# Masking two PSUM banks per ScalarE instruction in an eight-core masked-adjacency GNN kernel

## The diff under test

`mask_group` now covers two neighbouring PSUM banks in one instruction (`PAIR`, 8 column tiles of 112, an access pattern of 2 x 448), and there are two such pairs. `LAG` becomes 2 pairs, and `MASKED`, the number of masked buffers, 3 pairs. `turn_moving` writes its 112 columns as two 56-column halves behind column 448 of the two banks of a pair, so that it needs no bank of its own. `turn_own` and its copies move to the end. All positions that were counted in groups of 4 tiles are now counted in pairs.

```diff
@@ -70,11 +70,13 @@
     SLOTS = 3
     NODE_SLOTS = 4
     EARLY_STRIPS = 7
-    GROUPS = TILES // SIDE
-    GROUP = SIDE * G
-    MASKED = 6
-    MOVE = 7
-    LAG = 3
+    BANKFUL = 4
+    PAIR = 2 * BANKFUL
+    GROUPS = TILES // PAIR
+    GROUP = PAIR * G
+    MASKED = 3
+    MOVE = 3
+    LAG = 2
     HALVES = 2
     HALF = N // HALVES
     PIECES = 4
@@ -170,6 +172,9 @@
 
 
         own_mask_ps = [psum[:, 2 * k * BANK:2 * k * BANK + OWN] for k in range(2)]
+        pair_ps = [psum[:, 2 * k * BANK:2 * (k + 1) * BANK].rearrange("p (b n) -> p b n", n=BANK) for k in range(2)]
+        group_ps = [pair[:, :, 0:BANKFUL * G] for pair in pair_ps]
+        moving_ps = [pair[:, :, BANKFUL * G:BANKFUL * G + G // 2] for pair in pair_ps]
         own_sums = [bank(4)[:, 0:3 * (F + 1)].rearrange("p (a n) -> p a n", n=F + 1),
                     bank(5)[:, 0:2 * (F + 1)].rearrange("p (a n) -> p a n", n=F + 1)]
         turn_ps = [bank(k) for k in range(4)]
@@ -269,29 +274,13 @@
 
 
 
-        uses = [("moving", 0)]
-        for n in range(LISTED * GROUPS):
-            g, q = divmod(n, GROUPS)
-            if q == MOVE and g + 1 < LISTED:
-                uses.append(("moving", g + 1))
-            if q == 6 and g in (1, 2):
-                uses.append(("own_turn", g - 1))
-            uses.append(("group", n))
-
-        def bank_of(kind, k):
-            return turn_ps[uses.index((kind, k)) % len(turn_ps)]
-
-        def wait_bank(eng, kind, k):
-
-            at = uses.index((kind, k)) - len(turn_ps)
-            if at < 0:
-                eng.wait_ge(own_masked, TILES)
-                return
-            kind, k = uses[at]
-            if kind == "group":
-                eng.wait_ge(masked_ready, k + 1)
-            else:
-                eng.wait_ge({"moving": moving_ready, "own_turn": own_copied}[kind], k + 1)
+        def moving_at(g):
+
+            return moving_ps[((g - 1) * GROUPS + MOVE) % 2]
+
+        def banks_done(half):
+
+            return -(-half * TILES // (HALVES * BANKFUL))
 
         half_rows = adj_rows.rearrange("r (h n) -> (r h) n", h=HALVES)
 
@@ -417,26 +406,33 @@
 
                     pe.wait_ge(node_in[g % NODE_SLOTS], 16 * (g // NODE_SLOTS + 1))
                     pe.wait_ge(slots_marked, NODE_SLOTS)
-                    wait_bank(pe, "moving", g)
-                    nc.tensor.transpose(bank_of("moving", g)[:, 0:G], node[0:G, g % NODE_SLOTS, 0:P],
-                                        ident[0:G, 0:G]).then_inc(moving_turned, 1)
+                    if g == 0:
+                        pe.wait_ge(own_masked, TILES)
+                    for k in range(2):
+                        last = nc.tensor.matmul(moving_at(g)[:, k, :], node[0:G, g % NODE_SLOTS, 0:P],
+                                                ident[0:G, k * G // 2:(k + 1) * G // 2], start=True, stop=True)
+                    last.then_inc(moving_turned, 1)
 
                 def turn(n):
 
                     g, q = divmod(n, GROUPS)
+                    if n >= 2:
+                        pe.wait_ge(masked_ready, n - 1)
                     if q == 0:
                         pe.wait_ge(moving_ready, g + 1)
-                    h = q * HALVES // GROUPS
-                    if q * HALVES % GROUPS == 0:
-                        wait_raw(pe, g, h)
-                    wait_bank(pe, "group", n)
-                    for b in range(SIDE):
-                        j = q * SIDE + b
+                    for b in range(PAIR):
+                        j = q * PAIR + b
+                        h = j * HALVES // TILES
+                        if j * HALVES % TILES == 0:
+                            wait_raw(pe, g, h)
                         m = min(P, (h + 1) * HALF - j * ROWS)
-                        last = nc.tensor.matmul(bank_of("group", n)[0:m, b * G:(b + 1) * G],
+                        last = nc.tensor.matmul(group_ps[n % 2][0:m, b // BANKFUL, b % BANKFUL * G:(b % BANKFUL + 1) * G],
                                                 raw16[:, g % SLOTS, j * ROWS:j * ROWS + m], moving[:, g % 2, :],
                                                 start=True, stop=True)
-                    last.then_inc(turned, 1)
+                        if b % BANKFUL == BANKFUL - 1:
+                            last.then_inc(turned, 1)
+                    if q == MOVE and g + 1 < LISTED:
+                        turn_moving(g + 1)
 
                 def add_up(n):
                     g, q = divmod(n, GROUPS)
@@ -469,37 +465,35 @@
                 def turn_own(r):
 
                     pe.wait_ge(own_rectified, 1)
-                    wait_bank(pe, "own_turn", r)
                     for a in range(3 * r, min(OWN_TILES, 3 * r + 3)):
-                        last = nc.tensor.transpose(bank_of("own_turn", r)[:, a % 3 * ROWS:(a % 3 + 1) * ROWS], scaled[0:ROWS, a, :],
+                        last = nc.tensor.transpose(turn_ps[2 + r][:, a % 3 * ROWS:(a % 3 + 1) * ROWS], scaled[0:ROWS, a, :],
                                                    ident[0:ROWS, 0:ROWS])
                     last.then_inc(own_turned, 1)
 
-                emit = {"moving": turn_moving, "group": turn, "own_turn": turn_own}
-                emitted = 0
+                turn_moving(0)
                 for n in range(-LAG, LISTED * GROUPS):
 
-                    while emitted < len(uses) and n + LAG < LISTED * GROUPS and emitted <= uses.index(("group", n + LAG)):
-                        kind, k = uses[emitted]
-                        emit[kind](k)
-                        emitted += 1
+                    if n + LAG < LISTED * GROUPS:
+                        turn(n + LAG)
                     if n < 0:
                         continue
                     g, q = divmod(n, GROUPS)
                     add_up(n)
-                    if g == 1 and q == 2:
+                    if g == 1 and q == 1:
                         list_part(1)
-                    if g == 2 and q == 1:
+                    if g == 2 and q == 0:
 
                         pe.wait_ge(own_split, 1)
                         pe.wait_ge(list_ready, len(PARTS))
                         for a in range(OWN_TILES):
                             support(ROWS, a, at_keep16[:, a, :], a == 0, False)
-                    if g > 1 and q == 2:
+                    if g > 1 and q == 1:
                         support_tile(g - 2)
+                pe.wait_ge(masked_ready, LISTED * GROUPS)
+                for r in range(2):
+                    turn_own(r)
                 support_tile(LISTED - 2)
 
-                pe.wait_ge(masked_ready, LISTED * GROUPS)
                 pe.wait_ge(x1_ready, LISTED - 1)
                 pe.wait_ge(own_copied, 2)
                 pe.wait_ge(w_loaded, 32)
@@ -562,14 +556,16 @@
                     act.wait_ge(moving_turned, g + 1)
                     if g >= 2:
 
-                        act.wait_ge(turned, (g - 1) * GROUPS)
-                    nc.scalar.activation(moving[:, g % 2, :], bank_of("moving", g)[:, 0:G], ACT.Copy).then_inc(moving_ready, 1)
+                        act.wait_ge(turned, (g - 1) * TILES // BANKFUL)
+                    nc.scalar.activation(moving[:, g % 2, :].rearrange("p (k n) -> p k n", k=2), moving_at(g),
+                                         ACT.Copy).then_inc(moving_ready, 1)
 
                 def mask_group(n):
-                    act.wait_ge(turned, n + 1)
+                    act.wait_ge(turned, (n + 1) * PAIR // BANKFUL)
                     if n >= MASKED:
                         act.wait_ge(summed, n - MASKED + 1)
-                    nc.scalar.activation(masked[0:ROWS, n % MASKED, 0:GROUP], bank_of("group", n)[0:ROWS, 0:GROUP],
+                    nc.scalar.activation(masked[0:ROWS, n % MASKED, 0:GROUP].rearrange("p (k n) -> p k n", k=2),
+                                         group_ps[n % 2][0:ROWS],
                                          ACT.Relu, bias=minus_one[0:ROWS], saturate=False).then_inc(masked_ready, 1)
 
                 def root_tile(g):
@@ -607,20 +603,19 @@
                         if q == MOVE and g + 1 < LISTED:
                             copy_moving(g + 1)
                         mask_group(g * GROUPS + q)
-                        if g == 0 and q == 1:
+                        if g == 0 and q == 0:
                             root_own()
-                        if g == 0 and q == 8:
+                        if g == 0 and q == 3:
                             rectify_own()
-                        if q == 6 and g > 0:
+                        if q == 2 and g > 0:
                             root_tile(g - 1)
-                        if q == 9 and g > 0:
+                        if q == 4 and g > 0:
                             rectify_tile(g - 1)
-                        if g in (1, 2) and q == 6:
-                            r = g - 1
-                            tiles = slice(3 * r * ROWS, min(OWN_TILES, 3 * r + 3) * ROWS)
-                            act.wait_ge(own_turned, r + 1)
```

(9 more changed lines are left out.)

## The program it belongs to

```python
def reference(x, adj, h0, y, weight, bias):       # x 5000x128, adj 5000x5000 of 0/1, y one-hot 5000x16
    h = max(layernorm(x), 0)
    a = adj * (y @ y.T)                           # neighbours with the same label
    a = a / max(sum(abs(a), axis=1), 1e-12)
    x = x + 0.9 * (a @ h) + 0.1 * h0              # layer 0
    h = max(layernorm(x), 0)
    out = relu(concatenate([h, adj @ h], axis=1) @ weight + bias)
    return x + out                                # layer 1
```

## Where the time went without the edit

| | before |
|---|---|
| median of 3 runs | 264.85 us (263.48 to 264.95) |
| profiled execution, its own time | 265.54 us |
| its span on the slowest core (core 4) | 263.8 us (cores 255.8 to 263.8) |
| TensorE busy | 200.8 us, 76% |
| VectorE busy | 192.9 us, 73% |
| ScalarE busy | 162.5 us, 62% |
| GpSimd busy | 143.7 us, 54% |
| chain that ended last | PE 28%, DMA 25%, DVE 22%, POOL 13% |
| ScalarE masks `L572` | 170 of 125x448, mean 634 ns |

### Profiler output for the unedited kernel

How to read it: one execution, slowest core, us unless ns; L and a number is a source line. 1 busy time by engine, 2 the same in 40 slices (tenths; PEclk the granted TensorE clock), 3 DMA queues, 4 the chain that set the end, 5 groups by cost and what they waited for, 6 DMA issues and landing times.

```text
span 263.8 us, 5609 instructions; the slowest of 8 cores (255.8 to 263.8 us)
## 1 busy us (share of the span) xinstructions
PE 200.8 (76%) x2076; PEld 159.9 (61%) x2076; DVE 192.9 (73%) x502; ACT 162.5 (62%) x311; POOL 143.7 (54%) x153
## 2 busy tenths in 40 slices
PE   1954492978996789997679689876988888889830
PEld 0310272756895677785568578765876766768530
DVE  3079999797467999789377678898498858516891
ACT  2062856856903958597479479876877857858200
POOL 7000539689881487579476477767567747110100
PEclk9985589599979999999799799999799979979955
DMA  6999999969999977899999999999999999600010
GB/s 171 265 315 324 304 331 317 338 209 288 218 279 308 318 323 245 240 259 265 341 314 308 310 315 285 316 328 302 313 344 312 306 347 301 179 3 2 0 50 6
DMA packets 8768, 67.92 MB, mean 257 GB/s; under 512 B 1089, under 2 KB 1346, under 8 KB 3330
## 3 DMA queue, kind: packets, MB, share of 16 engines
q0 software_dynamic: 6256, 50.35, 61.7%
q1 hardware_dynamic: 2482, 17.18, 20.6%
HBM read 67.20 MB, written 0.33 MB: 256 GB/s over the span
## 4 chain that ended last, share of the span: by engine, by line
PE 28%; DMA 25%; DVE 22%; POOL 13%; issue 9%; SPq 1%; POOLq 0%; ACT 0%; DVEq 0%; ACTq 0%
DMA x_all<-node_rows,index 16%; PE psum L452 10%; DMA ring<-at_own 8%; PE psum L362 7%; DVE junk L762 6%; POOL raw L969 5%; PE psum L436 4%; DVE masked_own L688 4%; POOL x_all L978 3%; PE psum L351 3%; POOL x L989 3%; DVE stats L665 2%; PE psum L460 2%; DVE row_hot L717 2%; POOL second L997 1%
## 5 line engine op out<-in xcount | busy, mean ns | idle before, releaser
L452 PE MATMUL psum<-first,masked 125*128 125x257 f16 x680 | 110.0, 286 | 3.7 <-ACT masked L572 3.7
L572 ACT ACTIVATE masked<-psum,minus_one 125x448 fp8e4<-125x448 f32 x170 | 100.2, 634 | 19.6 <-PE psum L436 18.6
L762 DVE SCALAR_TENSOR_TENSOR junk<-raw 112x1250 fp8e4<-112x1250 f32 x68 | 101.2, 1504 | 3.8 <-ACT junk L549 3.8
L452 PEld LDWEIGHTS psum<-first,masked 125*128 125x128 fp8e4 x680 | 61.7, 103 | 10.7 <-ACT masked L572 4.2
L436 PE MATMUL psum<-moving,raw 128*128 128x112 bf16 (+1 forms) x680 | 64.2, 219 | 2.1 <-ACT ring L622 1.7
L436 PEld LDWEIGHTS psum<-moving,raw 128*128 128x128 bf16 (+1 forms) x680 | 53.9, 105 | 9.9 <-ACT ring L622 2.3
L969 POOL DMA_INDIRECT raw<-adj_rows,half_index x34 | 41.7, 1227 | 18.9 <-issue 14.2
L978 POOL DMA_INDIRECT x_all<-node_rows,index x17 | 28.3, 1662 | 12.5 <-PE psum L436 10.6
L362 PE MATMUL psum<-first,masked_own 125*128 125x128 f16 (+1 forms) x400 | 31.8, 238 | 3.5 <-POOL first L946 3.0
L351 PE MATMUL psum<-raw 96*128 96x512 bf16 (+1 forms) x80 | 21.1, 354 | 15.9 <-DVE masked_own L688 15.9
L362 PEld LDWEIGHTS psum<-first,masked_own 125*128 125x128 fp8e4 x400 | 28.0, 108 | 7.8 <-issue 5.4
(11 more groups left out here) (129 smaller groups left out, 215.4 us busy)
## 6 DMA issues: line engine op xcount, KB each, us to landing
ring<-at_own SPq DMA_DIRECT2D x5, 1562.5 KB, 23.3
raw<-at_own SPq DMA_DIRECT2D x2, 1562.5 KB, 37.8
x_all<-x_nodes SPq DMA_DIRECT2D x4, 640.0 KB, 27.4
at_keep<-at_own SPq DMA_DIRECT2D x1, 1562.5 KB, 11.5
raw<-y_t SPq DMA_DIRECT2D x1, 625.0 KB, 5.7
raw<-adj_rows,half_index POOLq DMA_INDIRECT x34
x<-h_own SPq DMA_DIRECT2D x1, 320.0 KB, 37.8
ring<-y_nodes SPq DMA_DIRECT2D x1, 320.0 KB, 11.9
```

The costliest lines, as they stand in the source:

```text
L452: last = nc.tensor.matmul(sum_ps[g % 2][:, 0:SUM], masked[0:ROWS, n % MASKED, b * G:b * G + P], first[0:ROWS, j, :], start=j == 0, stop=j ...
L572: nc.scalar.activation(masked[0:ROWS, n % MASKED, 0:GROUP], bank_of("group", n)[0:ROWS, 0:GROUP], ACT.Relu, bias=minus_one[0:ROWS], satura ...
L762: nc.vector.scalar_tensor_tensor(out=junk[0:G, k % 2 * PART:(k % 2 + 1) * PART], in0=entries, scalar=1.0, in1=entries, op0=ALU.is_equal, o ...
```

## Timing with the edit

The kernel now needs 4.6% more time.

The changed kernel takes 1.0461 times the time of the kernel before, with a 95% interval of 1.0334 to 1.0588. The profile is of the execution of 279.28 us, with a span of 275.1 us on core 1. Times in us of the experiments are medians of all executions, so they don't divide exactly to the ratios beside them.

What follows compares the result with a forecast made beforehand. The prediction took the DMA engines and the wait for node rows, not ScalarE, as the bound. Gaps +2, end +2, start +0.6 and masks -0.5 gave about +4 us, so 269 us, range 263.5 to 277.

Steps and rivals of the forecast that it cites:

- Bound by DMA, not by ScalarE: From 180 to 220 us: DMA engines always busy, ScalarE 14.4 of 20 us; shorter masks bring at most 0.5 us.
- One gather under way instead of two: Listed tiles: the next node gather waits for the support now placed after turn_moving(g+1), so only one can be under way.
- Latency falling from 10.5 to about 6 us as the queue drains: Node gathers: 10.5 us plus some 3 us exceeds a tile's 9.5 us, so the backlog drains and latency falls to about 6.
- Gaps in the DMA of 2 us in all: Streaming of the tiles: small gaps in the DMA, 0 to 0.3 us a tile, adding 2 us in all.
- The end, 2 us: After the last node row lands: 72 column tiles left to add instead of 64, and a support besides, about 2 us.
- The transposes of the own rows at the end: At the end of the kernel: the own transposes mostly hide behind VectorE's checks.
- The start, 0.6 us for the later support of the first tile: At the start: support_tile(0) comes four column tiles later, adding 0.6 us.
- ScalarE's saving of 0.17 us a pair: Masks: pairing saves an instruction's fixed part, an estimated 0.17 us a pair, some 0.8 us of ScalarE per tile.
- The forecast's direction: Whole kernel: slower by over 1%, chance 0.56; within 1% 0.32; faster by over 1% 0.12.

## Afterwards

### Why the prediction was right, and where a step was mis-sized

The main cause of the slowdown: in the changed kernel a node gather can be issued only after the previous one has landed. TensorE meets the transpose of node row g+1 just before the support of tile g-2 (the layer-1 product that reads that tile's node row), and that support frees the slot that the next gather waits for. The loop of gather, transposes, adding, support and issue takes a tile's whole time and sometimes more, so the DMA queue runs dry. With the support moved ahead of the transpose the kernel took 266.7 us beside 261.7 us of the kernel before, a ratio of 1.019 instead of 1.046. With a fifth node slot in the changed kernel, and its order kept, it took 264.87 us, a ratio of 1.012. With this order alone put into the kernel before, that one took 271.34 us, a ratio of 1.039.

- **Bound by DMA, not by ScalarE: right.** The prediction gave the shorter ScalarE work at most 0.5 us. The kernel before kept the DMA engines busy at a share of 0.995 from 120 to 220 us on the eight cores. When the changed kernel with the support first was given two single-bank masks again, 94.6 us of ScalarE instead of 82.8 us, its ratio to the kernel before went from 1.019 to 1.011, which is no loss.
- **One gather under way instead of two: right.** In the changed kernel a node gather was issued 2.9 to 4.7 us after the transpose of the previous node row had started, on all eight cores, and never ahead of it; in the kernel before it was 0.9 us ahead of it in the mean. The node gathers on the slowest core run from 98.2 to 237.9 us in 13 intervals, 10.7 us a tile, where the kernel before has 9.6 us on its slowest (97.1 to 221.5 us). From the fifth gather to the last, over all eight cores, it is 10.2 us against 9.3 us.
- **Latency falling from 10.5 to about 6 us as the queue drains: right in kind, too low in size.** The ten gathers on the chain take 6.1 to 10.7 us, 7.4 us in the mean. Over the eight cores the 84 node gathers that TensorE waited for took 5.0 to 10.8 us from issue to transpose, 7.2 us in the mean, and 44 of them under 7 us. With the support first the same count gave 9.9 us, and the kernel was faster. The Trainium skill says in "DMA: Bandwidth & Descriptors", section "Two DMAs through the same engine are not ordered", that descriptors of one queue on one DMA engine start in order. The traces agree: in the kernel before, with raw halves of 1.28 MB queued ahead, a node gather of 0.4 MB took 10.5 us in the mean, and the one of the changed kernel that was issued at 155.65 us, when the DMA engines had run idle, took 6.5 us.
- **Gaps in the DMA of 2 us in all: the mis-sized term.** The streaming from the first node transpose to the last grew from 151.3 to 159.2 us, 7.9 us in the mean of the cores, and the DMA share from 120 to 220 us fell from 0.995 to 0.904. The prediction took the loop as 6 us of latency plus some 3 us of transpose, adding, support and issue, just under the 9.5 us of a tile. Both terms were too low: 7.2 us and 3.3 us in the mean, 10.5 us for the gathers that TensorE waited for, and 10.2 us from one issue to the next over all of them. The latency didn't stay at 6 us, and the 3 us became up to 4.7 us where TensorE's granted clock was 0.50 after a long wait for the node row (150.9 to 154.8 us) instead of 1.00. The excess comes back from tile to tile instead of closing after a few. It is mainly this step that put the change at 269 us, 1.6% more, instead of the measured 4.6%.
- **The end, 2 us: too large.** From the last node transpose to the last add it took 11.0 us before and 12.0 us after. One reason shows in the rows of the slowest cores: the kernel before ran the first products after its last wait of 2.20 us at a granted clock of 0.59 (232.4 to 236.6 us; 0.86 us for four products instead of 0.45), while the changed kernel didn't wait for its last node row and had 1.00 from 243.1 to 250 us. The transposes of the own rows at the end cost nothing, as forecast: from the last add to VectorE's first result it took 9.8 us in both (244.40 to 254.17 us, and 255.40 to 265.16 us).
- **The start, 0.6 us for the later support of the first tile: about right for that step, too small in all.** From the first add of a listed tile to the first node gather that waits for a support it took 26.2 us before and 26.6 us after, 0.4 us. But the first add itself came 1.4 us later in the mean: 0.8 us of that lies between the first node transpose and the first add, which now stands behind eight column tiles instead of four, and the first transpose came 0.6 us later for a reason that the rows don't show.
- **ScalarE's saving of 0.17 us a pair: about right.** The mean durations, two of 634 ns against one of 1002 ns, differ by 266 ns, but masks that follow one another overlap. By busy time it was 94.6 us for 170 masks and 82.8 us for 85, 0.14 us a pair.
- **Missing: 2 us outside the spans.** In all 55 recorded executions of kernels that hand over the banks of PSUM one by one, the time exceeded the slowest core's span by 1.7 to 1.9 us. In all 30 that hand them over in pairs, also with two single-bank masks a pair, it did so by 3.4 to 4.2 us. With the 9.6 us by which the last add came later this makes 11.6 of the 12 us of the loss. The prediction had no such term, and what that time is, the profile doesn't show.

The forecast's direction and its main cause were right; that the time stayed inside the range of 263.5 to 277 us is owed to its width, as the forecast itself, 269 us, held a third of the loss.

Open is what makes the last 1 to 2%. With the gathers repaired in either way, or with single-bank masks besides, the kernel stays 1.1 to 1.9% above the one before, and 1.9% when both have five slots. That is 3 to 5 us, of which the 2 us outside the spans are a part. The transposes of a node row take 0.65 us instead of 0.31 us, with the DMA wait ahead of them on the path, and the hand-over by pairs is left in all these kernels, but no run isolates either.

### What to carry to other kernels

When the wait for one transfer and the release of the buffer for the next one stand in one engine's static order, look at which comes first. A release behind the wait for the previous transfer leaves one transfer under way, and the whole latency enters each turn. Here, with the DMA engines full, shrinking a busy engine's work was worth nothing that the runs could show, and regrouping it moved such a pair past each other without touching either. If the loop latency is close to the time of a step, take the loss as the mean excess times the number of steps, not as a small gap. Here the excess is some 0.8 us (10.2 us from one gather to the next, less the 9.5 us of a tile before), which over 12 intervals is an estimate of 9 us, and the streaming grew by 7.9 us.

### What the runs showed of the hardware that was not expected

- An activation reading two PSUM banks through a 2 x 448 pattern took 1002 ns, one of 448 elements 634 ns. In a row they overlap, so that durations overstate what is saved: six of 448 took 3.24 us together and three of 896 took 2.80 us, 0.15 us a pair instead of the 266 ns between the durations.
- The transpose of 112 columns written as two float32 matmuls of 56 columns each appears as four instructions, 0.65 us in all. The same data through one transpose instruction took 0.31 to 0.32 us.
- The time of an execution exceeded the slowest core's span by 3.4 to 4.2 us in all executions of the kernels with pairs and by 1.7 to 1.9 us in all of those without.
- The granted clock of TensorE was 0.50 in the 3.9 us after a wait of 5.49 us for a node row, and 1.00 after one of 0.94 us.
